# First loads on a second queue, earlier warm-up, and a last convolution in two parts: a GRU and two mixtures of experts in one kernel

## The chip, the cores and the metric

The kernel runs on one core of one Trainium2 chip. The metric is the device time of one execution in microseconds (us), lower is better. The time before is 495.34 us, the median of three runs (494.91 to 497.34).

## What is computed

The input x is 4 sequences of 256 time steps with 256 channels. Two layers follow each other; each adds its result to its input. Without the setup the reference is:

```
# layer 0: GRU over time, then a mixture of 8 experts (128 wide, top 2) and a shared expert
r = sigmoid(x_t @ W_ih_r + b + h @ W_hh_r + b);  z = sigmoid(... same with z)
n = tanh(x_t @ W_ih_n + b + r * (h @ W_hh_n + b));  h = (1 - z) * n + z * h
x = x + shared(hs) + sum_e down_e(silu(gate_e(p_e * hs)) * up_e(p_e * hs))
# layer 1: causal depthwise convolution over time, 4 taps, whose weight is the
# condition vector cond (4 x 256), then 8 small experts (16 wide, top 2 of a softmax)
c = conv1d(x, cond) + conv_b
x = x + sum_e gate_e(c) * up_e(silu(down_e(c)))
```

The GRU is serial: each of its 256 steps needs the one before. All data are float32.

## The kernel before

Time is cut into 8 chunks of 32 steps. With 4 sequences a chunk is 128 columns, and the 256 channels are two halves of 128 partitions. The five engines run programs of their own, written out by hand and joined by semaphores; there is no planner. Each program calls `run(c, gru, pre, moe0, moe1)` for c = 0 to 9. In `run(c)` the 32 GRU steps of chunk c stand in order, and behind each step, at step numbers written in the code, pieces of other work: the input projections of chunk c + 1 (`pre_rz` L752, `pre_in` L767), layer 0's experts of chunk c - 1 (`moe0_part`) and layer 1 of chunk c - 2 (`moe1_part`). Because an engine works in program order, a piece that waits holds up what stands behind it.

Chunk 7 has no GRU after it. In `run(8)` ("the tail"), `TAIL_STEPS` (33) step numbers carry layer 0's experts of chunk 7 (nine units u0 to u8, the shared one first) and, shifted by `moe1_step` to s - 6, layer 1 of chunk 6. A unit is gate and up on TensorE at 3u and 3u + 1 (L794, L798), a sigmoid on ScalarE (L434), two products on VectorE at 3u + 2 (L546, L557), a transpose on TensorE at 3u + 5 (L812), a copy on ScalarE (L444), and the down product at 3u + 8 (L821), summed into ps_moe0. At the last step number VectorE adds x (`x_res`, loaded by L340) and writes `x1` (L588). In `run(9)` only layer 1 of chunk 7 is left.

Layer 1 of a chunk is: convolution of `x1` on VectorE, four taps by two halves (`conv`, L600 and L604, at step numbers 0, 1, 6, 7); projection on TensorE (L837, 8 and 10); the largest logit and the ranks (L614 to L625, 12 and 13); three sigmoids on ScalarE (L452 to L456, 13); the softmax over the chosen (L629 to L647, 15 and 16); the gated activations (L653, 18); a transpose (L844, 19), a copy (L460), the up products of both halves (L849, 20 and 22), the sum with `x1` (L661, 24) and one store (L344). At 25, L664 copies the last 12 columns of `x1` in front as the next chunk's carry.

At the start SP issues six loads in this order: `small` (condition and biases), `z_bias_rows`, `x_pre`, two parts of `w_ih`, `w_hh`. GpSimd sets `ident`, `before` and `ones` and makes masks of the first two. TensorE waits for all five of these, runs four warm-up products (`keep_warm`, L878), then the biases of chunk 0 (`bias_part`, L738 and L740), `pre_rz` and `pre_in`. In chunk 0 `keep_warm` follows every GRU step but 27 and 28. `bias_part` is computed once more in chunk 0 behind steps 12, 14, 16 and 18, copied at 20 (L676) and used for all later chunks. Two further blocks of warm-up products stand in `run(9)` behind 7 (six) and 18 (seven). In the trace a product of this size shows as two records.

## Time and profile before

| what | value |
|---|---|
| median of three runs | 495.34 us (494.91 to 497.34) |
| the profiled execution's own time | 494.13 us |
| its span, first to last instruction | 492.1 us |
| mean granted TensorE clock | 1.000 |
| TensorE busy | 473.2 us (96%) |
| VectorE busy | 386.3 us (79%) |
| ScalarE busy | 204.9 us (42%) |
| GpSimd busy | 100.5 us (20%) |

The busy shares are means over three very different stretches: a head of 10.7 us up to the first GRU step, 256 GRU steps up to 465.1 us, and 27 us behind the last of them. The tables of the page don't separate these; the timeline of a window does.

### The profile page before, as it was taken

How to read it: one execution, taken by the hardware profiler on the slowest of the kernel's cores; microseconds unless marked ns; L12 is line 12 of the kernel's file. 1: busy time of each engine (PE TensorE's matmuls, PEld its weight loads, DVE VectorE, ACT ScalarE, POOL GpSimd, SP SyncE). 2: the span in 40 equal slices, each digit the busy share in tenths (PEclk: the TensorE clock that was granted, in tenths of full speed). 3: DMA queues.
4: the chain of work that ended last, by engine and by line, in shares of the span. 5: the costliest groups of instructions: out<-in, count | busy, mean ns of one | idle time of the engine just before them, and what ended most of it. 6: DMA issues, size and time to landing. Idle time of an engine off the chain costs nothing.

```text
span 492.1 us, 33277 instructions
## 1 busy us (share of the span) xinstructions
PE 473.2 (96%) x14670; PEld 368.1 (75%) x14670; DVE 386.3 (79%) x1710; ACT 204.9 (42%) x972; POOL 100.5 (20%) x521
## 2 busy tenths in 40 slices
PE   8999999999999999999999999999999999999897
PEld 6667767777787767777777877787777777777676
DVE  2666678777988789887889779887898778887775
ACT  2333344443444434444444444444344434444341
POOL 1222222222222222222222222222222222222100
PEclk9999999999999999999999999999999999999999
DMA  4122320000000000000000000000000000000000
GB/s 151 57 75 75 94 54 4 5 5 15 15 4 6 15 26 5 4 4 17 25 4 6 4 26 15 5 4 15 27 5 5 4 15 15 5 5 15 15 1 23
DMA packets 8258, 10.67 MB, mean 22 GB/s; under 512 B 1329, under 2 KB 6705, under 8 KB 8114
## 3 DMA queue, kind: packets, MB, share of 16 engines
q1 hardware_dynamic: 8114, 8.55, 5.7%
q8 instruction: 115, 1.88, 1.7%
q14 instruction: 29, 0.24, 0.2%
HBM read 7.50 MB, written 1.05 MB: 17 GB/s over the span
## 4 chain that ended last, share of the span: by engine, by line
PE 85%; DVE 10%; issue 2%; ACT 2%; POOL 0%; POOLq 0%; DVEq 0%
PE ps_r L728 19%; PE ps_z L728 11%; PE ps_hn L723 10%; PE ps_gu L798 8%; PE ps_moe L821 8%; PE ps_gu L794 7%; PE ps_r L708 6%; PE ps_gu L878 5%; PE ps_gi L752 3%; DVE ps_r L492 2%; DVE cand_in L494 2%; DVE ps_r L503 2%; DVE hid L519 2%; PE ps_t L812 2%; PE ps_z L708 2%
## 5 line engine op out<-in xcount | busy, mean ns | idle before, releaser
L373 POOL TENSOR_TENSOR hist<-hid,ones 128x8 f32<-128x8 f32 x256 | 53.5, 209 | 362.7 <-DVE hid L519 362.7
L403 ACT ACTIVATE ps_r<-ps_r 128x8 f32<-128x8 f32 x256 | 41.5, 162 | 205.4 <-DVE ps_r L492 204.9
L492 DVE STREAM_TRANSPOSE ps_r<-ps_r 128x64 f32<-128x64 f32 x256 | 67.5, 264 | 72.1 <-PE ps_r L728 70.0
L728 PE MATMUL ps_r<-w_hh,hid 128*8 128x64 f32 x4096 | 106.5, 221 | 12.0 <-DVE hid L519 10.4
L728 PE MATMUL ps_z<-w_hh,hid 128*32 128x64 f32 x4096 | 110.2, 224 | 0.0
L723 PE MATMUL ps_hn<-w_hh,hid 128*4 128x64 f32 x4096 | 104.1, 219 | 0.0
L728 PEld LDWEIGHTS ps_r<-w_hh,hid 128*8 128x8 f32 x4096 | 60.9, 94 | 53.3 <-DVE hid L519 37.7
L728 PEld LDWEIGHTS ps_z<-w_hh,hid 128*32 128x32 f32 x4096 | 88.4, 143 | 0.1
L494 DVE STREAM_TRANSPOSE cand_in<-ps_hn 128x64 f32<-128x64 f32 x256 | 76.2, 298 | 0.0
L723 PEld LDWEIGHTS ps_hn<-w_hh,hid 128*4 128x4 f32 x4096 | 70.3, 87 | 0.0
L508 DVE STREAM_TRANSPOSE ps_hn<-z_rows 128x64 f32<-128x64 f32 x256 | 66.5, 260 | 0.2
L503 DVE TENSOR_TENSOR_SCAN ps_r<-ps_r,cand_in 128x24 f32<-128x24 f32 x256 | 55.1, 215 | 8.8
L519 DVE TENSOR_TENSOR_SCAN hid<-ps_hn,hid 128x24 f32<-128x24 f32 x256 | 52.9, 207 | 10.6 <-ACT hid L409 0.4
L409 ACT ACTIVATE hid<-ps_r 128x8 f32<-128x8 f32 x256 | 47.4, 185 | 28.7 <-DVE ps_r L503 0.2
L406 ACT ACTIVATE z_rows<-ps_z 128x64 f32<-128x64 f32 x256 | 57.4, 224 | 2.1 <-PE ps_z L728 0.2
L370 POOL TENSOR_TENSOR hid<-hid,ones 128x8 f32<-128x8 f32 x256 | 57.2, 223 | 1.5 <-DVE hid L482 1.5
L821 PE MATMUL ps_moe<-hidden_c,down 128*128 128x128 f32 x288 | 50.4, 298 | 0.0
L794 PE MATMUL ps_gu<-gate_up,hist 128*128 128x256 f32 x132 | 45.9, 429 | 0.0
L798 PE MATMUL ps_gu<-gate_up,hist 128*128 128x256 f32 x132 | 45.8, 429 | 0.0
L878 PE MATMUL ps_gu<-ones,ident 128*128 128x256 f32 x122 | 39.6, 427 | 2.2 <-POOL before L359 2.2
L821 PEld LDWEIGHTS ps_moe<-hidden_c,down 128*128 128x128 f32 x288 | 37.6, 190 | 4.5
L708 PE MATMUL ps_r<-gi_rz,ident 128*8 128x64 f32 x1024 | 38.1, 220 | 0.6 <-DVE ps_hn L508 0.2
(115 smaller groups left out, 428.5 us busy)
## 6 DMA issues: line engine op xcount, KB each, us to landing
gate_up<-in_gu SPq DMA_DIRECT2D x8, 256.0 KB, 2.8
x_pre<-in_x_c SPq DMA_DIRECT2D x8, 128.0 KB, 2.1
down<-in_dn SPq DMA_DIRECT2D x8, 128.0 KB, 2.3
x_res<-in_x_c SPq DMA_DIRECT2D x8, 128.0 KB, 2.5
out_c<-out_sb SPq DMA_DIRECT2D x8, 128.0 KB, 1.8
w_hh<-in_w_hh SPq DMA_DIRECT2D x1, 768.0 KB, 6.5
w_ih<-in_w_ih SPq DMA_DIRECT2D x1, 512.0 KB, 4.2
w_ih<-in_w_ih SPq DMA_DIRECT2D x1, 256.0 KB, 4.2
```

What stands on the lines that cost most here:

```text
L492: nc.vector.transpose(turned_r[:, :], ps_r[:, 0:BLOCK]).then_inc(r_turned, 1)
L494: nc.vector.transpose(turned_slot(cand_in[:, 3 * HB * s:3 * HB * s + 3 * BLOCK], 3, 1), halves_of(ps_hn[:, 0:BLOCK])).then_inc(cand_parts, 1)
L503: nc.vector.tensor_tensor_scan(cand_out[:, :], cand_mul[:, :], cand_in[:, 3 * HB * s:3 * HB * (s + 1)], 0.0, ALU.mult, ALU.add).then_inc(a ...
L508: nc.vector.transpose(turned_slot(upd_mul[:, :], 3, 2), halves_of(z_rows[:, :])).then_inc(upd_parts, 1)
L519: nc.vector.tensor_tensor_scan(hid_part(s + 1, 0), upd_mul[:, at:at + 3 * HB], hid_part(s, 2), 0.0, ALU.mult, ALU.add).then_inc(h_ready, 1)
L708: last = nc.tensor.matmul(gate_round(ps, quad, steps), ident[:, B * steps * rnd:B * steps * (rnd + 1)], gate_cols(gi_rz, None, gate, quad) ...
L723: last = nc.tensor.matmul(gate_out(ps, quad), hid_cols(s, k), gate_cols(w_hh, k, gate, quad), start=(k == 0), stop=(k == HALVES - 1), skip ...
L728: last = nc.tensor.matmul(gate_round(ps, quad, steps), hid_in_round(s, k, steps), gate_cols(w_hh, k, gate, quad), start=False, stop=True, ...
L794: nc.tensor.matmul(gu_bank(u, gru)[:, 0:2 * I0], x[:, 0, :], gate_up[:, u, 0, :], start=True, stop=False)
L798: last = nc.tensor.matmul(gu_bank(u, gru)[:, 0:2 * I0], x[:, 1, :], gate_up[:, u, 1, :], start=False, stop=True)
L821: last = nc.tensor.matmul(ps_moe0[:, half * P:(half + 1) * P], down[:, u, half * P:(half + 1) * P], hidden0_c[u % 2][:, :], start=(u == 0 ...
L878: nc.tensor.matmul(bank[:, 0:P * blocks], ident[:, :], ones[:, 0:blocks, :], start=True, stop=True)
```

## The change

Five edits, none of which changes what is computed:

1. `small`, `z_bias_rows` and `x_pre` are issued by ScalarE at its start, no longer by SP ahead of the weights.
2. GpSimd sets `ones` first; TensorE starts its four warm-ups (now `ones` by `ones`) when that is done. One `keep_warm` is added between the biases and `pre_rz`.
3. Chunk 0: the bias products move to steps 2, 4, 6, 8 with no `keep_warm` behind them, their copy to step 10, and the eight `pre_rz` products to 10, 12, ..., 24 (were 20, 20, 21, ..., 26).
4. Chunk 7's convolution is split. The tail computes the part of x (the residual) at step numbers 6, 7, 9, 10, 12, 13, 15, 16 on VectorE into `y_last`; once the experts' sum is there, `conv_experts` adds the four taps of each half from PSUM, one half after the other, and only then is `x1` written. Layer 1 of chunk 6 is shifted two numbers later (s - 8), `TAIL_STEPS` is 34. The projection of each half waits for that half alone.
5. Chunk 7's up products go to two banks, and each half is added and stored by itself. The last two carry copies go. The warm-up blocks in `run(9)` have three and four products (were six and seven).

```diff
+        RES_AT, RES_CONV_AT = 3, (6, 7, 9, 10, 12, 13, 15, 16)
+        TAIL_STEPS = 3 * (UNITS - 1) + down_at(False) + 2
-            return s - 6 if moe0 and not gru else s
+            return s - 8 if moe0 and not gru else s
...
-            sp.dma_start(small[:, :, :], small_d).then_inc(loaded_small, 16)
-            sp.dma_start(z_bias_rows[:, :, :], bias_d).then_inc(loaded_small, 16)
-            sp.dma_start(x_pre[:, :, :], x_c[0]...).then_inc(x_pre_loaded, 16)
...
+                if moe1 and c - 2 == CHUNKS - 1:
+                    for half in range(HALVES):
+                        sp.wait_ge(out_ready, c - 1 + half)
+                        sp.dma_start(out_c[c - 2][:, half * P:(half + 1) * P], out_sb[:, half, :]).then_inc(stored, 16)
...
+            act.dma_start(small[:, :, :], small_d).then_inc(loaded_small, 16)
+            act.dma_start(z_bias_rows[:, :, :], bias_d).then_inc(loaded_small, 16)
+            act.dma_start(x_pre[:, :, :], x_c[0]...).then_inc(x_pre_loaded, 16)
             act.wait_ge(biases_ready, BIASES)
...
+                if not gru and s == RES_AT:
+                    dve.wait_ge(x_res_loaded, 16 * (q + 1))
+                    dve.wait_ge(x1_ready, q)
+                    nc.vector.tensor_copy(x_res[:, :, 0:CARRY], x1[:, :, P:P + CARRY]).then_inc(res_carried, 1)
+                if not gru and s in RES_CONV_AT:
+                    dve.wait_ge(res_carried, 1)
+                    conv_residual(*divmod(RES_CONV_AT.index(s), TAPS))
                 if s == (X1_AT if gru else TAIL_STEPS - 1):
                     dve.wait_ge(down_summed, UNITS * (q + 1))
+                    if not gru:
+                        for half in range(HALVES):
+                            for tap in range(TAPS):
+                                conv_experts(half, tap)
...
+            def conv_residual(half, tap):
+                src = x_res[:, half, B * tap:B * tap + P]
+                w = cond[:, half, tap:tap + 1]
+                if tap == 0:
+                    nc.vector.tensor_scalar(y_last[:, half, :], src, w, conv_b[:, half:half + 1], ALU.mult, ALU.add)\
+                      .then_inc(last_conv, 1)
+                else:
+                    dve.wait_ge(last_conv, TAPS * half + tap)
+                    nc.vector.scalar_tensor_tensor(y_last[:, half, :], src, w, y_last[:, half, :], ALU.mult, ALU.add)\
+                      .then_inc(last_conv, 1)
+            def conv_experts(half, tap):
+                dve.wait_ge(last_conv, CONV_OPS + TAPS * half + tap)
+                late = CARRY - B * tap
+                nc.vector.scalar_tensor_tensor(y_last[:, half, late:P], ps_moe0[:, half * P:(half + 1) * P - late],
+                                               cond[:, half, tap:tap + 1], y_last[:, half, late:P], ALU.mult,
+                                               ALU.add).then_inc(last_conv, 1)
...
-            FIRST_RZ_AT = (20, 20, 21, 22, 23, 24, 25, 26)
-            BIAS_AT = (12, 14, 16, 18)
+            FIRST_RZ_AT = (10, 12, 14, 16, 18, 20, 22, 24)
+            BIAS_AT = (2, 4, 6, 8)
-            LONE_WARM_UPS = {7: 6, 18: 7}
+            LONE_WARM_UPS = {7: 3, 18: 4}
-                    if gru and (moe0 or s not in IN_AT) and (s >= STEPS - 2 or not moe0):
+                    if gru and (moe0 or s not in IN_AT + BIAS_AT) and (s >= STEPS - 2 or not moe0):
...
+            pe.wait_ge(pool_const, 1)
+            for _ in range(WARM_UPS):
+                nc.tensor.matmul(ps_gu[:, 0:D], ones[:, 0, :], ones[:, :, :], start=True, stop=True)
             pe.wait_ge(pool_const, POOL_CONSTS)
-            for _ in range(WARM_UPS):
-                keep_warm()
             pe.wait_ge(biases_ready, BIASES)
...
+            keep_warm()
             pe.wait_ge(loaded_in_rz, 16)
```

## Rows read from the trace of the kernel before

**Rows 1.** The page: the span, and the chain that ended last, by engine.

```profile
span 492.1 us, 33277 instructions
PE 85%; DVE 10%; issue 2%; ACT 2%; POOL 0%; POOLq 0%; DVEq 0%
```

**Rows 2.** Timeline of the head: start us, us, engine, line, what, [idle before <-releaser].

```profile
0.80 1.28 ACT L395 ACT_TABLE_LOAD   x1 [0.80 <-PEq L962]
1.03 0.31 POOL L354 MEMSET ones<- 128x256 f32 x1
2.02 0.62 SPq L312 DMA_DIRECT2D w_ih<-in_w_ih  x1
2.16 3.78 PE L878 MATMUL ps_gu<-ones,ident 128*128 128x256 f32 x8 [2.16 <-POOL before L359]
3.77 0.20 ACT L395 ACTIVATE table_warm<-small 128x1 f32<-128x1 f32 x1 [1.69 <-DVE cand_in L484]
5.73 1.06 PE L738 MATMUL ps_gi<-ident,r_bias 128*128 128x128 f32 x4
7.58 2.05 PE L752 MATMUL ps_gi<-w_ih,x_pre 128*128 128x128 f32 x16
```

**Rows 3.** The page's DMA issues: KB each, us from issue to landing.

```profile
w_hh<-in_w_hh SPq DMA_DIRECT2D x1, 768.0 KB, 6.5
```

**Rows 4.** Stretch, us, busy PE, PEld, DVE, ACT, POOL (instructions), clock, DMA share, GB/s.

```profile
12.47:37.24 24.77, 23.34 (x768) 16.03 (x768) 16.17 (x70) 7.99 (x42) 5.23 (x28) 1.00 0.22 67
37.24:57.17 19.93, 19.84 (x632) 14.60 (x636) 13.28 (x56) 6.28 (x33) 4.10 (x22) 1.00 0.25 79
49.93:51.69 1.76, 1.72 (x61) 1.25 (x53) 1.16 (x5) 0.57 (x3) 0.38 (x2) 1.00 0.08 30
```

**Rows 5.** Timeline of the tail, 469 to 482 us.

```profile
469.02 0.59 DVE L600 TENSOR_SCALAR y<-x,small 128x128 f32<-128x128 f32 x2
...
471.25 0.35 DVE L546 SCALAR_TENSOR_TENSOR act_gate<-ps_hn,probs,sig_gate 128x128 f32<-128x128 f32 x1 [0.46 <-ACT sig_gate L434]
...
471.90 1.13 DVE L604 SCALAR_TENSOR_TENSOR y<-x,small,y 128x128 f32<-128x128 f32 x4
...
473.09 0.50 PE L837 MATMUL ps_moe<-proj,y 128*128 128x136 f32 x2
...
473.86 0.59 PE L798 MATMUL ps_z<-gate_up,hist 128*128 128x256 f32 x2
...
474.49 0.37 ACT L434 ACTIVATE sig_gate<-ps_z,probs 128x128 f32<-128x128 f32 x1 [1.43 <-PE ps_z L798]
...
474.89 0.35 DVE L546 SCALAR_TENSOR_TENSOR act_gate<-ps_z,probs,sig_gate 128x128 f32<-128x128 f32 x1 [1.21 <-ACT sig_gate L434]
...
475.54 0.16 DVE L614 TENSOR_REDUCE top<-ps_moe 128x1 f32<-128x8 f32 x1
...
477.19 0.19 DVE L629 RECIPROCAL sig_dn<-sig_dn 128x8 f32<-128x8 f32 x1
...
478.24 0.35 DVE L546 SCALAR_TENSOR_TENSOR act_gate<-ps_hn,probs,sig_gate 128x128 f32<-128x128 f32 x1
...
479.23 0.33 PE L844 MATMUL ps_moe<-ident,gated 128*128 128x128 f32 x1 [0.25 <-DVE gated L653]
...
480.58 1.24 PE L821 MATMUL ps_moe<-hidden_c,down 128*128 128x128 f32 x8
```

**Rows 6.** Timeline of the end, chunk 7's layer 1.

```profile
482.84 1.66 DVE L604 SCALAR_TENSOR_TENSOR y<-x,small,y 128x128 f32<-128x128 f32 x6
484.55 0.73 PE L837 MATMUL ps_moe<-proj,y 128*128 128x136 f32 x4
487.43 0.29 DVE L653 TENSOR_TENSOR gated<-act,gate 128x128 f32<-128x128 f32 x1
488.14 0.27 PE L844 MATMUL ps_moe<-ident,gated 128*128 128x128 f32 x1
489.98 0.34 SPq L344 DMA_DIRECT2D out_c<-out_sb  x1
```

More of the change, by code:

```diff
@@ L91, in build @@
         x_pre = sb("x_pre", [P, HALVES, P])
-        x_res = sb("x_res", [P, HALVES, P])
+        x_res = sb("x_res", [P, HALVES, CARRY + P])
         x1 = sb("x1", [P, HALVES, CARRY + P])
@@ L180, in build @@
         conv_step = sem("conv_step")
+        last_conv = sem("last_conv")
+        res_carried = sem("res_carried")
         proj1_summed = sem("proj1_summed")
@@ L339, in run @@
                         sp.wait_ge(x1_ready, c - 1)
[L340 removed]
+                    sp.dma_start(x_res[:, :, CARRY:CARRY + P], x_c[c - 1].rearrange("p (c t) -> p c t", c=HALVES))\
                       .then_inc(x_res_loaded, 16)
[L342 removed]
+                if moe1 and c - 2 == CHUNKS - 1:
+                    for half in range(HALVES):
+                        sp.wait_ge(out_ready, c - 1 + half)
+                        sp.dma_start(out_c[c - 2][:, half * P:(half + 1) * P], out_sb[:, half, :]).then_inc(stored, 16)
+                elif moe1:
                     sp.wait_ge(out_ready, c - 1)
@@ L347, in _ @@
             iterations(run)
-            sp.wait_ge(stored, 16 * CHUNKS)
+            sp.wait_ge(stored, 16 * (CHUNKS + 1))
         @block.gpsimd
         def _(pool):
+            nc.gpsimd.memset(ones[:, :, :], 1.0).then_inc(pool_const, 1)
             nc.gpsimd.memset(ident[:, :], 0.0).then_inc(pool_const, 1)
             nc.gpsimd.memset(before[:, :, :], 1.0).then_inc(pool_const, 1)
-            nc.gpsimd.memset(ones[:, :, :], 1.0).then_inc(pool_const, 1)
             pool.wait_ge(pool_const, 3)
@@ L605, in conv @@
                           .then_inc(conv_step, 1)
+            def conv_residual(half, tap):
[14 more added lines that the diff above has]
+                                               ALU.add).then_inc(last_conv, 1)
             def moe1_part(q, s):
-                if s == 0:
+                last_chunk = q == CHUNKS - 1
+                if s == 0 and not last_chunk:
                     dve.wait_ge(x1_ready, q + 1)
-                if s in (0, 1, 6, 7):
+                if s in (0, 1, 6, 7) and not last_chunk:
                     conv(q, (0, 1, 6, 7).index(s))
@@ L656, in moe1_part @@
                       .then_inc(gated1_ready, 1)
-                if s == 24:
+                if s == 24 and last_chunk:
+                    for half in range(HALVES):
+                        dve.wait_ge(moe1_summed, q + 1 + half)
+                        if half == 0:
+                            dve.wait_ge(stored, 16 * q)
+                        nc.vector.tensor_tensor(out_sb[:, half, :], (ps_moe1, ps_t)[half][:, 0:P],
+                                                x1[:, half, CARRY:CARRY + P], ALU.add).then_inc(out_ready, 1)
+                elif s == 24:
                     dve.wait_ge(moe1_summed, q + 1)
@@ L662, in moe1_part @@
                                             x1[:, :, CARRY:CARRY + P], ALU.add).then_inc(out_ready, 1)
-                if s == 25:
+                if s == 25 and q < CHUNKS - 2:
                     nc.vector.tensor_copy(x1[:, :, 0:CARRY], x1[:, :, P:P + CARRY]).then_inc(carried, 1)
@@ L829, in moe1_part @@
                     k = (8, 10).index(s)
+                    source = y
+                    if q == CHUNKS - 1:
+                        source = y_last
+                        pe.wait_ge(last_conv, CONV_OPS + TAPS * (k + 1))
+                    elif k == 0:
+                        pe.wait_ge(conv_step, CONV_OPS * (q + 1))
                     if k == 0:
-                        pe.wait_ge(conv_step, CONV_OPS * (q + 1))
                         placed = min(q + 3, CHUNKS)
@@ L836, in moe1_part @@
                             pe.wait_ge(out_ready, q)
-                    last = nc.tensor.matmul(ps_moe1[:, 0:E1 * I1 + E1], y[:, k, :], proj1[:, k, :], start=(k == 0),
+                    last = nc.tensor.matmul(ps_moe1[:, 0:E1 * I1 + E1], source[:, k, :], proj1[:, k, :], start=(k == 0),
                                             stop=(k == HALVES - 1))
@@ L848, in moe1_part @@
                         pe.wait_ge(gated1_c_ready, q + 1)
-                    last = nc.tensor.matmul(ps_moe1[:, half * P:(half + 1) * P], up1[:, half * P:(half + 1) * P],
-                                            gated1_c[:, :], start=(half == 0), stop=True, skip_group_check=True)
-                    if half == HALVES - 1:
+                    split = q == CHUNKS - 1
+                    into = ps_t[:, 0:P] if split and half == 1 else ps_moe1[:, half * P:(half + 1) * P]
+                    last = nc.tensor.matmul(into, up1[:, half * P:(half + 1) * P], gated1_c[:, :],
+                                            start=(half == 0 or split), stop=True, skip_group_check=True)
+                    if split or half == HALVES - 1:
                         last.then_inc(moe1_summed, 1)
             RZ_AT = (2, 4, 6, 12, 14, 16, 18, 24)
-            FIRST_RZ_AT = (20, 20, 21, 22, 23, 24, 25, 26)
-            BIAS_AT = (12, 14, 16, 18)
+            FIRST_RZ_AT = (10, 12, 14, 16, 18, 20, 22, 24)
+            BIAS_AT = (2, 4, 6, 8)
             IN_AT = (27, 27, 28, 28)
```

12 lines of the change are left out of this document (5 added, 7 removed).

## The prediction, written before the changed kernel ran

> **What bounds the kernel now.** I read the page's chain of waits first: 85% of it is TensorE and 10% VectorE [rows 1]. TensorE isn't at its peak, though. The timeline of any GRU step shows it waiting for the state and then running a fixed set of small products, and the busy time by stretch puts a step at 24.77 / 14 = 1.77 us [rows 4]. The change leaves a GRU step as it is. So what can move is the head (10.7 us), what rides on the steps of chunk 0, the tail of chunk 7's experts and the end. For these I read the timelines [rows 2, 5, 6], asking at each instruction which wait ended last. The whole change touches some 40 of 492.1 us, and 0.5% is 2.5 us, which is about what a measurement of this kernel can tell from no change.
>
> **Head (edits 1 and 2).** TensorE starts at 2.16, released by the last mask [rows 2]. `ones` takes 0.31 us to set; as the first memset at about 0.80 it is ready at 1.11, and TensorE starts near 1.15: 1.0 us sooner. The eight warm-up records take 3.78 us, 0.47 each, and the four bias records of 128 columns 1.06, while the 16 records of `pre_rz` take 2.05, 0.13 each. So TensorE is at the lower of its levels (1.2 GHz) up to some point shortly after 7.58 and at 2.4 GHz behind it, 5 to 6 us after its first product. If that distance stays, the rise also comes 1.0 sooner; the added `keep_warm` (two records: 0.94 at the low level, half of that at the high one) then falls on the rise and costs about 0.4. Net 1.0 - 0.4 = 0.6 sooner. The other inputs: SP spends from 0.80 to 2.02 on three issues [rows 2]; without them every weight is issued 1.2 sooner. `w_hh` is issued two 0.62 issues behind 2.02, at 3.3, and lands 6.5 later [rows 3] at 9.8; then at 8.6, ahead of a first GRU step at about 10.0. The biases are ready at 3.77 now, needed at 1.15 + 3.78 = 4.93. Bounds: if TensorE's level rises at the same moment as now, the gain is 0.1; if it rises earlier still, TensorE could be 1.2 sooner, where the weights' landing stops it; if the biases come late (a rival below), it is a loss of up to 0.3. I take -0.6.
>
> The Trainium skill (TensorE: Matmul & The Clock Gate, "What's actually happening") says that the monitor behind this clock runs freely and isn't reset by the kernel's start, so that the moment of the rise varies between executions. One trace can't show this. By that rule the head's gain would be a spread over the bounds above and not one number. The same skill (DMA: Bandwidth & Descriptors, "Issuing engines are not separate DMA queues") says that a second issuing engine saves only the sequencer's time; the trace agrees that there is such a time, the 1.2 us above, and I count no bandwidth.
>
> **Chunk 0 (edit 3).** Steps 1 to 14 take 1.77 each. The next eleven take 19.93 instead of 11 x 1.77 = 19.47 [rows 4]: 0.46 of surplus, where a bias product of one row and a warm-up, or two `pre_rz` products and a warm-up, or one of them with an input round, are too long for TensorE's gap. A step with one `pre_rz` and a warm-up but no input round takes 1.76 (49.93 to 51.69), so the new even places cost nothing. The biases without a warm-up are shorter than that. Copying the biases at step 10 fits VectorE's gap as it did at 20. -0.45, with bounds -0.5 and +0.1 (the copy may stick out by a tenth).
>
> **Tail (edit 4).** Eight more operations of VectorE stand in its program. Independent operations of this kind follow each other by 0.26 (four in 1.13, with 0.35 for the last), dependent ones by 0.35 + 0.03. The walk, against [rows 5]:
> - At 469.02, where the old convolution starts, stand two residual taps, the second dependent: 0.37 + 0.27, then u2's two products (0.38 + 0.27), then six operations (old taps 0 and 1, residual taps 2 and 3) at 0.26. u3 starts at 471.9. Before: 471.25, after an idle 0.46 for its sigmoid.
> - Two residual taps (0.64), then u4 at 473.2, then six operations; the old convolution's last ends at 475.25. Before it ended at 471.90 + 1.13 = 473.03.
> - TensorE's projection L837 of chunk 6 waits for that. It now stands behind u5's gate and up, which end at 474.2 (transpose of u3 at 472.7, then 0.16 + 0.45 + 0.86). So TensorE stands still for 1.1 and has both done at 475.6; before it had them at 473.86 + 0.43 = 474.3. +1.35, and the queue behind it (transposes, down, u6's gate and up) moves with it: u6's products start at 477.9.
> - The ranks (from 475.54) filled the idle 1.2 us ahead of u6. They are now behind u6, and ScalarE's three sigmoids, which need them, stand ahead of u7's sigmoid. u7's products start at 479.75 instead of 478.24: +1.5.
> - The softmax, 1.05 from 477.19 to 478.24, was ahead of u7 and is now ahead of u8 (481.45), and the gated activations are behind u8, done at 482.4. The transpose L844 starts at 482.45 instead of 479.23: +3.2. TensorE waits for it with nothing before it in order but finished work.
> - Then up (after a copy of 0.28), transpose, down, up, down: 2.35. The experts' sum is there at 484.8; before at 480.58 + 1.24 = 481.82.
> So +2.95. Upper bound +3.6 (`x_res` now lands in 512-byte rows, and the carry copy at number 3 may wait for it). Lower bound 0, if all of it hid. Nearest to the rows is the walk itself, which moves only instructions that the trace shows; I take it.
>
> **End (edits 4 and 5).** Before, sum and convolution take from 481.82 to 484.50, 2.68, and the projection 0.73 [rows 6]. Now eight dependent operations at 0.375 (three pairs are a little narrower), 3.0, and then only the second half's projection, 0.50 as for a pair that waited [rows 5]: 3.6 against 3.46 with the hops, +0.15. Writing `x1` (0.4) lies beside that projection. L844 ended at 488.41, 0.69 behind the gated activations (487.72), because the 14 records of seven warm-ups stood in front; one that only waits for them takes a hop of 0.05 and 0.33 [rows 5]. Eight records (0.235 each, half of the 0.47 above) end 1.9 us after the projection, while the gated activations come 2.4 after it (487.72 against 485.28). -0.3. The store: the second half's sum ends about when the whole did, and SP issues it right behind the first half's 0.34; being half as long it lands perhaps 0.15 sooner. Together -0.3; bounds -0.6 and, by the clock rival, +1.7.
>
> **Sum.** -0.6 - 0.45 + 2.95 - 0.3 = +1.6 us. Against the profiled execution (494.13, span 492.1 and 2.0 around it) that is 495.7. The median of the runs, 495.34, is 1.2 above the profiled one; I predict for the median: 496.9 us.
>
> **Rivals.**
> - *The tail hides it.* VectorE has idle 0.46 and 1.21 there [rows 5], and more around u7 and u8, so eight operations (2.3 us) might fit. Against it: the idle lies in other places than the operations, and TensorE's projection waits in order. Time: 495.34 - 0.6 - 0.45 - 0.3 = 494.0, not slower. Chance 0.2.
> - *The small loads come late.* ScalarE's table load is at 0.80 for 1.28 us, far ahead of the activation behind it (3.77) [rows 2]; if the three issues fall behind it, or the small transfers share the queues with 512 KB of weights, the biases come 1.3 to 2.3 later (the first is the table load, the second adds 1 us for the shared queues, an estimate), at 5.1 to 6.1 against the 4.93 at which TensorE wants them. Price up to 0.9 from the head's gain: 497.8. Chance 0.14.
> - *The clock falls at the end, slower than before.* TensorE stands still 1.1 us at the projection, over 1 at L844, and about 1.1 between the two halves' projections, with fewer warm-ups. If the level falls to 1.2 GHz there, the projection, the transpose and the up products (0.5, 0.33 and 0.71) cost about 0.75 more, by the ratio of 1.06 to 0.73 for four records [rows 2, 6]; the eight warm-up records take 3.8 instead of 1.9, end behind the 2.4 us of the softmax and hold up L844 by 1. Price 1.7: 498.6, slower by 0.66%. It decides once the level has fallen ahead of the second block of warm-ups. For it: the last 10 us are already the least busy. Against: in GRU steps TensorE also waits, and the granted clock stays 1.00 [rows 4]. Chance 0.12.
>
> **How the numbers follow.** Forecast 0.5, rivals 0.46, something else 0.04. The forecast's own range is 495.6 to 498.1. Reaching to the first rival on one side and most of the third on the other gives 494.2 to 498.4. Slower by over 0.5% (497.8): most of the clock rival, part of the late loads, and a tenth of the forecast, 0.2. Faster by over 0.5% (492.9) needs every lower bound at once: 0.03. Within: 0.77.
>
> **What would show it.** Head: first GRU product near 10.1, not 10.7. Chunk 0: 25 steps from step 1 in 44.25, not 44.70. Tail: a TensorE idle of about 1.1 us in front of L837, released by the old convolution, and one of over 1 us in front of L844; experts' sum 19.7 us behind the last GRU update, not 16.7. End: L844 0.4 behind the gated activations. If TensorE doesn't idle at L837, the walk is wrong and the time is near 494.

## The result, and the profile of the changed kernel

The changed kernel takes 501.98 us (median of 5, 497.46 to 503.17), the kernel before beside it 495.68 (5, 494.91 to 497.34): a ratio of 1.0105, 95% interval 1.0072 to 1.0138. It is 1% slower. The forecast was 496.9 with a range of 494.2 to 498.4, so the sign of its sum was right and its size was not.

The profiled execution of the changed kernel is its fastest, 497.46 us, with a span of 495.7; that of before took 494.13 with 492.1. So there are two differences to explain: 3.3 us between the two profiled executions, and a further 3 between those and the medians. The two traces show the first and only experiments bear on the second.

The page of the changed kernel, as in [rows 1]:

```profile
span 495.7 us, 33256 instructions
PE 83%; DVE 12%; issue 3%; ACT 2%; POOL 0%; POOLq 0%; DVEq 0%; ACTq 0%
```

VectorE has gained two points of the chain and "issue" one.

Three marks cut the traces: the start of VectorE's first state update (`hid`, L519 before, L527 after), that of the last one, and the moment when the experts' sum of chunk 7 is complete.

| stretch, us | before | after | difference | forecast |
|---|---|---|---|---|
| head, up to the first update | 12.21 | 11.79 | -0.42 | -0.6 |
| 255 steps up to the last update | 452.73 | 453.46 | +0.73 | -0.45 |
| tail, up to the experts' sum | 16.88 | 20.05 | +3.17 | +2.95 |
| end, up to the span's end | 10.26 | 10.40 | +0.14 | -0.3, with the line below |
| outside the span | 2.05 | 1.76 | -0.29 | |

The head's timeline, answering [rows 2]; the last column in brackets is the idle time before and who ended it:

```profile
0.80 0.31 POOL L357 MEMSET ones<- 128x256 f32 x1 [0.29 <-POOLq L1017]
1.16 3.61 PE L966 MATMUL ps_gu<-ones 128*128 128x256 f32 x8 [1.16 <-POOL ones L357]
1.21 0.74 ACTq L399 DMA_DIRECT2D z_bias_rows<-in_bias  x1
2.36 1.28 ACT L403 ACT_TABLE_LOAD   x1 [2.36 <-issue]
4.17 0.41 DVE L482 TENSOR_TENSOR z_bias<-z_bias_rows 1x256 f32<-1x256 f32 x1 [1.94 <-DMA z_bias_rows<-in_bias]
5.48 0.68 PE L785 MATMUL ps_gi<-ident,r_bias 128*128 128x128 f32 x4 [0.70 <-issue]
7.26 1.95 PE L799 MATMUL ps_gi<-w_ih,x_pre 128*128 128x128 f32 x16
```

TensorE starts 1.00 sooner, as forecast, but the bias rows land so late that VectorE begins with them at 4.17 (before: 2.52), and TensorE stands still for 0.70 in front of the biases: the rival of the late small loads. In return its clock had already risen to the upper level at 5.48: four bias records take 0.68, before 1.06. The trace also holds clock records, of which the first begins at the rise: at 4.47 here, at 7.21 in the trace of before.

The tail's timeline, answering [rows 5]:

```profile
472.25 0.35 DVE L554 SCALAR_TENSOR_TENSOR act_gate<-ps_hn,probs,sig_gate 128x128 f32<-128x128 f32 x1
...
475.04 0.61 DVE L623 SCALAR_TENSOR_TENSOR y<-x,small,y 128x128 f32<-128x128 f32 x2
...
475.71 0.50 PE L888 MATMUL ps_moe<-proj,y 128*128 128x136 f32 x2 [1.02 <-DVE y L623]
...
478.30 0.35 DVE L554 SCALAR_TENSOR_TENSOR act_gate<-ps_r,probs,sig_gate 128x128 f32<-128x128 f32 x1 [1.73 <-ACT sig_gate L442]
...
478.95 0.16 DVE L654 TENSOR_REDUCE top<-ps_moe 128x1 f32<-128x8 f32 x1
...
480.21 0.35 DVE L554 SCALAR_TENSOR_TENSOR act_gate<-ps_hn,probs,sig_gate 128x128 f32<-128x128 f32 x1 [0.38 <-ACT sig_gate L442]
...
481.91 0.34 DVE L554 SCALAR_TENSOR_TENSOR act_gate<-ps_gu,probs,sig_gate 128x128 f32<-128x128 f32 x1
...
482.56 0.28 DVE L693 TENSOR_TENSOR gated<-act,gate 128x128 f32<-128x128 f32 x1
...
482.90 0.33 PE L895 MATMUL ps_moe<-ident,gated 128*128 128x128 f32 x1 [1.12 <-DVE gated L693]
```

Read it from below: TensorE waits 1.12 us for the gated activations, which stand behind u8 (481.91); u8 stands behind the softmax, and that behind u7 (480.21) and the ranks (from 478.95), which stand behind u6 (478.30); u6 waited 1.73 us for its sigmoid, whose products stood in TensorE's queue behind L888; and L888 waited 1.02 for the old convolution, whose last pair starts at 475.04.

The end, answering [rows 6]:

```profile
485.34 3.01 DVE L642 SCALAR_TENSOR_TENSOR y_last<-ps_moe,small,y_last 128x116 f32<-128x116 f32 x8
488.41 0.50 PE L888 MATMUL ps_moe<-proj,y_last 128*128 128x136 f32 x2 [1.02 <-DVE y_last L642]
488.74 1.89 PE L931 MATMUL ps_gu<-ones,ident 128*128 128x256 f32 x8
490.73 0.22 DVE L687 TENSOR_SCALAR gate<-chosen,total 128x8 f32<-128x8 f32 x1
491.43 0.29 DVE L693 TENSOR_TENSOR gated<-act,gate 128x128 f32<-128x128 f32 x1 [0.47 <-DVE gate L687]
491.78 0.33 PE L895 MATMUL ps_moe<-ident,gated 128*128 128x128 f32 x1 [1.14 <-DVE gated L693]
```

The transpose L895 now follows the gated activations by 0.35 (before 0.71), but these wait 0.47 for nothing that the profile shows; before, they stood 0.10 behind their predecessor.

### The profile page after: what moved, and what is told of

Same layout as the page of the kernel before. It is cut to its first block, busy times and chain, and to the rows that moved or that the text cites. A ratio compares the mean times of both kernels' runs of the same rounds, so it can differ in the third digit from the quotient of the medians.

```text
span 495.7 us, 33256 instructions
## 1 busy us (share of the span) xinstructions
PE 471.0 (95%) x14652; PEld 365.0 (74%) x14652; DVE 388.9 (78%) x1718; ACT 204.2 (41%) x972; POOL 99.8 (20%) x521
## 4 chain that ended last, share of the span: by engine, by line
PE 83%; DVE 12%; issue 3%; ACT 2%; POOL 0%; POOLq 0%; DVEq 0%; ACTq 0%
PE ps_r L775 19%; PE ps_z L775 11%; PE ps_hn L770 10%; PE ps_gu L845 8%; PE ps_moe L868 7%; PE ps_gu L841 7%; PE ps_r L755 6%; PE ps_gu L931 3%; PE ps_gi L799 3%; DVE ps_r L500 2%; DVE cand_in L502 2%; DVE ps_r L511 2%; DVE hid L527 2%; PE ps_t L859 2%; PE ps_z L755 2%
## 5 line engine op out<-in xcount | busy, mean ns | idle before, releaser
L527 DVE TENSOR_TENSOR_SCAN hid<-ps_hn,hid 128x24 f32<-128x24 f32 x256 | 52.9, 207 | 10.4 <-DVE ps_hn L516 0.2
L755 PEld LDWEIGHTS ps_r<-gi_rz,ident 128*8 128x8 f32 x1024 | 16.3, 87 | 27.7 <-ACT hid L417 20.6
```

Source lines behind the costliest of these rows:

```text
L527: nc.vector.tensor_tensor_scan(hid_part(s + 1, 0), upd_mul[:, at:at + 3 * HB], hid_part(s, 2), 0.0, ALU.mult, ALU.add).then_inc(h_ready, 1)
L755: last = nc.tensor.matmul(gate_round(ps, quad, steps), ident[:, B * steps * rnd:B * steps * (rnd + 1)], gate_cols(gi_rz, None, gate, quad) ...
```

## The experiments

"The stretch" below is the time from the start of the last state update to the span's end: 27.13 us before, 30.45 in the changed kernel. "First update" is the moment at which the first state update starts. Both come from one trace of each kernel.

### The parts alone

`again` is the changed kernel once more. `head_only` is the kernel before with edits 1 and 2, `chunk0_only` with edit 3, `tail_only` with edits 4 and 5; their diffs are the parts of the diff shown. All four ran on one chip with 27 executions of the kernel before.

> The changed kernel once more, unchanged. Its profiled execution took 497.46 (span 495.7), its other four 501.9 to 503.2 (spans 500.2 to 501.4): some 4.5 us are in none of the traces read so far. Theory A (two modes of the head: TensorE's level rises late in most executions, so that early GRU steps are longer than 1.77): a trace of about 500 has the extra time before 40 us. Theory B (instruction supply: the profiled execution already has TensorE idle by 'issue' within GRU steps 201, 203, 226, 228, 230, which cost 1.1 us; in most executions there are more of them): steps longer than 1.77 scattered over the run. Time by both: 501 to 503 in most executions.

> Before with edits 1 and 2 alone (loads on ScalarE, ones first, early warm-ups, one more keep_warm). By the two profiles the head gains 0.4 us: 495.3 or so. Theory A: this edit makes the second mode, and most executions take 4 to 5 us more, near 500. Theory B: the head has no part in it, 495.3.

> Before with edit 3 alone (bias products at 2 to 8 with no warm-up behind them, projections at even steps, bias copy at 10). By the profiles -0.15 to -0.45: 495.3. A variant of theory A: the four steps without a warm-up let TensorE's level fall or keep it from rising in some executions, then near 500. Theory B: 495.3.

> Before with edits 4 and 5 alone (split convolution, shift by 8, split store, fewer warm-ups at the end). By the walk +2.95 in the tail and about -0.1 at the end: 498.5. Theory A: no second mode, 498.5 in all executions. A third theory C (the end: fewer warm-ups and gaps, TensorE's level falls there in most executions): 500 or more.

| kernel | median, us | ratio, 95% | mean less the mean before | first update | stretch |
|---|---|---|---|---|---|
| again | 500.63 | 1.0089 (1.0056 to 1.0122) | +4.5 | 12.08 | 30.45 |
| head_only | 495.99 | 1.0012 (0.9984 to 1.0040) | +0.8 | 12.07 | 27.13 |
| chunk0_only | 495.59 | 1.0008 (0.9981 to 1.0035) | +0.1 | 14.12 | 27.14 |
| tail_only | 499.59 | 1.0072 (1.0045 to 1.0100) | +3.6 | 14.31 | 30.47 |

By means the parts add up to 0.8 + 0.1 + 3.6 = 4.5, which is the whole; that they meet so well is partly luck, since each interval reaches about 1.4 us to either side. Only the loss of edits 4 and 5 is clear of noise. No gain of the head shows, but the interval of `head_only` holds the -0.6 of the forecast as well as a loss of 2. The stretch repeats to within 0.02 us in kernels with the same tail; the first update doesn't repeat, though `chunk0_only` and `tail_only` have the head of before.

No theory was met as it stood. `again` was expected at 501 to 503 in most executions; two of six are there, and its traced execution (498.40) is again one of the shorter. The strong form of the head's theory, most executions of `head_only` near 500, is refuted: six lie at 494.65 to 496.10 and four at 498.00 to 499.55. `tail_only` was expected at 498.5 in all executions and scatters from 497.25 to 501.23, about a median of 499.59. The first comparison showed +6.3 between the medians and this one +4.9, so over 1 us of the first is scatter.

### The tail taken apart

`shift6` is the changed kernel with layer 1 of chunk 6 back at s - 6; `shift8_alone` is the kernel before with nothing but that shift and two more step numbers; `interleaved` is the changed kernel with `conv_experts` called tap by tap with the halves alternating.

```diff
# shift6
-            return s - 8 if moe0 and not gru else s
+            return s - 6 if moe0 and not gru else s
# shift8_alone, from the kernel before
-        TAIL_STEPS = 3 * (UNITS - 1) + down_at(False) + 1
+        TAIL_STEPS = 3 * (UNITS - 1) + down_at(False) + 3
-            return s - 6 if moe0 and not gru else s
+            return s - 8 if moe0 and not gru else s
# interleaved
-                        for half in range(HALVES):
-                            for tap in range(TAPS):
+                        for tap in range(TAPS):
+                            for half in range(HALVES):
                                 conv_experts(half, tap)
```

> The changed kernel with layer 1 of chunk 6 back at s - 6 in the tail; the eight residual operations stay where they are. Read: the stretch from the last GRU update to the end of the span, 27.1 to 27.2 us in both traces without edits 4 and 5 and 30.4 to 30.5 in the three with them. Theory 1 (the shift by two numbers costs more than the operations: TensorE's projection stands behind u5's gate and up, and the softmax behind u7): walked through, the residual operations alone delay the convolution of chunk 6 by 1.25, so 28.7. Rival (the eight operations are the price, the shift is innocent): 30.4 again.

> The kernel before with the shift to s - 8 alone (TAIL_STEPS is 35, since the carry copy, kept here, must precede the last x1), no split convolution. Theory 1: the old convolution ends at about 474.7 on the clock of the trace before instead of 473.0, then the same disorder of ranks and softmax: +2.2 to +2.6, so 29.4 to 29.8. Rival: 27.2 to 27.4.

> The changed kernel with the eight expert taps alternating between the halves, so that an operation no longer waits for the one right before it. In the changed kernel they take 3.01 us, 0.375 each. Theory (dependence costs 0.11 each): 8 x 0.265 + 0.09 = 2.2, the second projection follows the first, and the stretch after the last update falls by 0.6 to 0.7, to 29.8. Rival (reading PSUM sets the pace of 0.375, not the wait): no change, 30.4.

Each of the three is one execution, so only its stretch is read and not its time. `shift6`: 495.11 us, stretch 28.48; forecast 28.7. So of the 3.3 us that the stretch grew, the shift is worth 2.0 and the rest, the eight residual operations with 0.1 of the end, 1.3. `shift8_alone`: 500.20 us, stretch 30.72, above the forecast of 29.4 to 29.8, and in this trace the clock fell (granted 0.51 in 485 to 488 us). What stands ahead of that fall shows the shift by itself:

```profile
484.18 0.33 PE L844 MATMUL ps_moe<-ident,gated 128*128 128x128 f32 x1 [1.12 <-DVE gated L653]
```

The last update is at 467.43, so the transpose stands 16.75 behind it, and 14.29 before. With nothing of the new convolution in it, the shift alone costs 2.5 us, within the 2.2 to 2.6 expected; the remaining 1.1 of the tail's growth comes with the fall.

`interleaved`: 496.71 us, stretch 30.48 where 29.8 was expected. The eight operations did take 2.11 us instead of 3.01, since no operation waits for its predecessor. The 0.9 gained there were lost ahead of them, where the experts' sum came 20.97 behind the last update instead of 20.05, as the busy time by stretch shows (us, then PE, PEld, DVE, ACT, POOL busy, granted clock, DMA share, GB/s):

```profile
479.00:482.00 3.00, 1.76 (x11) 1.12 (x9) 2.51 (x14) 1.25 (x6) 0.00 (x0) 1.00 0.00 0
482.00:485.00 3.00, 2.48 (x13) 2.29 (x14) 0.43 (x2) 0.55 (x2) 0.00 (x0) 0.74 0.02 5
485.00:488.00 3.00, 3.00 (x13) 2.39 (x12) 2.53 (x10) 0.00 (x0) 0.00 (x0) 0.69 0.13 44
```

TensorE is busy 1.76 of 3 us ahead of the fall, with the wait of 1.12 at L895 across its end; then the granted clock is 0.74 and 0.69, the means of stretches in which it was partly at full speed and partly at half. By the clock records it falls at 483.43, 1.27 behind the end of that wait; in `shift8_alone` at 485.06, 0.88 behind the end of the same wait (L844). The rival of the clock exists, but it is an event of single executions: the traces of the changed kernel, `again` and `tail_only` have the same wait of 1.12 and no fall behind it. And it sits around the experts' sum, not at the end where I had put it.

### A tail without the loss

`hidden_residual` is the changed kernel with the shift at s - 6, alternating halves, warm-up blocks of four and four, and the residual operations where the trace of before had VectorE idle:

```diff
-            RES_AT, RES_CONV_AT = 3, (6, 7, 9, 10, 12, 13, 15, 16)
+            RES_AT, RES_CONV_AT = 3, (9, 15, 15, 16, 16, 27, 31, 31)
```

> The changed kernel with s - 6, alternating expert taps, and the residual operations only where VectorE was idle in the trace before: one behind u2, four behind u4, one behind u8, two behind the sum of chunk 6's output; four warm-ups at 7 in run(9) instead of three. Theory: the experts' sum is not delayed (16.9 us behind the last update), the end gains 0.9 (convolution 2.2 instead of 2.7 and projection, L844 0.3 sooner): 26.2 to 26.6 for the stretch, and a time about 1 us under the kernel before, 494.7, if the head and chunk 0 do nothing. Rival (any operation added to the tail's VectorE costs its full 0.26): 2.1 more.

The stretch is 26.38, as forecast (26.2 to 26.6), 0.75 below before. In TensorE's timeline neither pair of the projection waits, and the wait at the transpose is 0.25 instead of 1.12:

```profile
477.46 0.50 PE L889 MATMUL ps_moe<-proj,y 128*128 128x136 f32 x2
478.66 0.39 PE L889 MATMUL ps_moe<-proj,y 128*128 128x136 f32 x2
483.60 0.33 PE L896 MATMUL ps_moe<-ident,gated 128*128 128x128 f32 x1 [0.25 <-DVE gated L694]
```

(L889 and L896 are L888 and L895 here; the last update is at 469.32, so the projection stands 8.14 behind it, and 10.46 in the changed kernel.) The experts' sum comes 16.9 us behind the last update, as before the change. The median, though, is 496.63 (10 executions, 493.16 to 498.80) beside 495.27: ratio 1.0000 (0.9967 to 1.0032). The loss of 4 to 5 us is gone; the gain of 1.1 (0.75 and 0.3 outside the span) doesn't show, nor is it excluded. This trace's first update is at 15.62, 3.8 later than in the changed kernel's profiled execution, with the same head.

### The head by itself

Four kernels leave out everything but the head and GRU steps 0 to 3, and end with a constant block of stores: with the head of before (`head_before`), of the changed kernel (`head_both`), with edit 2 alone (`head_warm`), and `head_both` with two further warm-up products ahead of the biases (`head_filled`):

```diff
             pe.wait_ge(pool_const, POOL_CONSTS)
+            for _ in range(2):
+                keep_warm()
             pe.wait_ge(biases_ready, BIASES)
```

> The head of the kernel before and GRU steps 0 to 3, nothing behind them but a constant block of stores; all other work is left out. Read: the spread of the spans over the executions. In whole kernels the first GRU update starts at 12.2 in two traces of this head and at 14.1 to 14.3 in two others, in which the projections still run at the lower level of TensorE's clock. Theory (two moments of the rise): two clusters of spans about 2 us apart. Rival (the 2 us come from the load of whole kernels, not from the clock): one cluster.

> The same with edits 1 and 2. Whole kernels with this head show the first update at 11.8 to 12.1 in five traces and at 15.6 in one. Theory: again two clusters, 0.1 to 0.4 below and 1.3 to 1.5 above those of head_before, about 3.7 apart, with the upper one in a third to a half of the executions, so a median that is no better. Rival: all executions at the lower cluster, and edit 1 and 2 gain 0.3.

> The same with edit 2 alone (ones first, warm-ups from 1.16, one more keep_warm), the small loads back on SP in front of the weights, so that the biases are ready at 3.8 and TensorE has no gap of 0.8 between 4.95 and 5.76. Theory (the gap puts the rise off): the upper cluster moves down by 1 us or more or is rarer than in head_both. Rival (only the moment of the first product counts): as head_both.

> head_both with two more warm-ups in the gap, so that TensorE works from 1.16 on without one (they cost up to 1.8 us at the lower level, of which 0.8 is the gap). Theory: the upper cluster nears the lower one. Rival: head_both plus 0.2 to 1.0 everywhere.

| kernel | spans of its executions, us | mean |
|---|---|---|
| head_before | 25.4, 23.6, 23.1, 22.4, 23.2, 22.7 | 23.4 |
| head_both | 24.9, 25.1, 24.9, 22.9, 22.7, 22.7 | 23.9 |
| head_warm | 24.6, 22.7, 22.5, 22.4, 22.9, 24.6 | 23.3 |
| head_filled | 23.5, 23.4, 23.0, 23.6, 24.2, 24.5 | 23.7 |

Each scatters over 1.5 to 3 us, more than the heads differ, so this doesn't rank them. What it shows is the scatter itself, in the shortest program that has it; two of them show the two groups that were expected (`head_both` 22.7 to 22.9 and 24.9 to 25.1, `head_warm` 22.4 to 22.9 and 24.6). The four traces differ by when TensorE's rate doubles: the 16 records of `pre_rz` take 3.78 us in `head_before`, 2.85 in `head_both`, 3.06 in `head_warm` and 1.95 in `head_filled`, and the clock records put the rise at 11.61, 10.26, 10.21 and 5.90. The idle time in front of the biases was only 0.16 in `head_both`: in so short a program the bias rows were ready at 3.79, not at 4.08 to 4.45 as in the full kernels, so the wait under suspicion was hardly in it. For this part the experiment was a miss. The full kernels with the new head say more: with 0.76 to 0.82 of idle time in front of the biases the rise was early in three traces (`again`, `head_only`, `shift6`) and late in two (`hidden_residual`, `after_warm`), so that idle time alone doesn't decide it.

### What was still open: the median 4.5 us above the trace

`old_head` is `hidden_residual` with edits 1 and 2 taken back; `old_head_warm` is that with the warm-up blocks of the end at six and seven products; `after_warm` is the changed kernel with those blocks:

```diff
-            LONE_WARM_UPS = {7: 3, 18: 4}
+            LONE_WARM_UPS = {7: 6, 18: 7}
```

> The kernel hidden_residual with edits 1 and 2 (the head) taken back: head of the kernel before, chunk 0 of the changed kernel, the tail with the residual taps hidden, the shift back at s - 6, the expert taps alternating between the halves. Nothing is left out of the computation. Theory (the head's edits cost on average because the rise of TensorE's clock is more often late behind them, a first GRU update at 15.6 us; before 12.2 or 14.2): the stretch behind the last GRU update stays at 26.4 us (before 27.16), 0.8 less, 0.3 less around the span, and chunk 0 0.1 to 0.4 less, so the median is 494.3 to 495.0, ratio 0.997 to 0.999, and the spread of the runs narrower than that of hidden_residual (493.16 to 498.80). Rival (the head makes no difference, what scatters lies in the GRU steps and the tail): the median is that of hidden_residual, 496.6, ratio 1.000.

> The kernel old_head with the warm-up blocks of the end back at six and seven products (old_head: four and four). Nothing is left out. Theory of the clock (the shortened blocks let TensorE fall to its lower level at the end in some executions): the mean granted clock is 0.999 to 1.000 in every execution, and the median is 0.3 to 0.8 us below old_head's, though the stretch behind the last update is 0 to 0.4 longer in an execution in which the clock doesn't fall. Rival (it is the idle time at the projection in the tail, which only the old convolution's place causes, or chance): no difference in the clock, and the median 0 to 0.4 above old_head's.

> The changed kernel with the warm-up blocks of the end at six and seven products (changed kernel: three and four). Nothing is left out. Theory of the clock: if the shortened blocks are what lets the granted clock fall (mean 0.993 to 0.997 in some executions of the changed kernel), it stays at 0.999 to 1.000 here and the median is about 0.5 us below the changed kernel's 500.6 to 502.0, although L895 waits up to 0.4 us for the longer second block. Rival 1 (the idle in the tail, over 1 us at L888, is what lets it fall, with the blocks as they are): the clock falls here in as many executions, and the median is 0 to 0.4 above. Rival 2 (the surplus of the changed kernel's median over its profiled execution, 4.5 us, is the head's late clock rise): the median stays at 500.6 to 502.5 in either case.

| kernel | median, us (executions) | ratio, 95% | first update | stretch |
|---|---|---|---|---|
| after_warm | 500.50 (6) | 1.0076 (1.0046 to 1.0105) | 15.36 | 31.57 |
| old_head | 494.47 (12) | 0.9970 (0.9944 to 0.9996) | 13.97 | 26.39 |
| old_head_warm | 493.80 (5) | 0.9934 (0.9905 to 0.9964) | 11.95 | 26.75 |

The trace of `after_warm` is what the profiled execution of the changed kernel wasn't: one of 501.89 us, from the middle of the scatter. It differs from that trace in the head and the tail above all. TensorE in its head:

```profile
1.16 3.78 PE L966 MATMUL ps_gu<-ones 128*128 128x256 f32 x8 [1.16 <-POOL ones L357]
5.71 1.19 PE L785 MATMUL ps_gi<-ident,r_bias 128*128 128x128 f32 x4 [0.77 <-issue]
8.99 3.62 PE L799 MATMUL ps_gi<-w_ih,x_pre 128*128 128x128 f32 x16
```

Every record up to the end of `pre_rz` has the duration of the lower level: 1.19 for the biases (0.68 in the other trace), 3.62 for `pre_rz` (1.95). The first update comes at 15.36 instead of 11.79: +3.57. In its tail:

```profile
486.21 0.33 PE L895 MATMUL ps_moe<-ident,gated 128*128 128x128 f32 x1 [1.11 <-DVE gated L693]
...
487.40 1.07 PE L868 MATMUL ps_moe<-hidden_c,down 128*128 128x128 f32 x4
...
488.69 1.06 PE L868 MATMUL ps_moe<-hidden_c,down 128*128 128x128 f32 x4
...
489.54 3.33 PE L931 MATMUL ps_gu<-ones,ident 128*128 128x256 f32 x12
...
496.22 0.33 PE L895 MATMUL ps_moe<-ident,gated 128*128 128x128 f32 x1
```

Just over one microsecond behind the end of the wait at L895 the clock falls (487.27), and the last down products take 1.07 and 1.06 for four records (0.61 in the changed kernel's trace), and the experts' sum is 21.18 us behind the last update instead of 20.05: +1.13. The level is back within the first warm-up block (12 records in 3.33; at full speed they take 2.75 in `old_head_warm`). With the steps between (453.21, -0.25) that is 3.57 + 1.13 - 0.25 = +4.45 of the 4.43 between 497.46 and 501.89. This is one execution against one; how often either part occurs, it doesn't say.

So the longer warm-up blocks didn't keep the clock here: it fell ahead of the first of them, and the mean clock is 0.997 in two of the six executions. At the end they neither cost nor gained (10.40 in both). For the changed kernel that speaks against the theory of the shortened blocks, whose sign was to be a clock of 0.999 to 1.000 throughout. The median decides nothing: 500.50 lies at the lower end of the 500.5 to 502.5 expected if the head's late rise is what lifts it, and also where the other theory put it, 0.5 below 500.6 to 502.0.

`old_head` met its expectation for the median (494.3 to 495.0) and the ratio, not for a narrower scatter (492.60 to 497.92). It lies in two groups, seven executions at 492.60 to 494.61 and five at 496.31 to 497.92, and the profiled one, 497.13, is of the upper, with a first update at 13.97 and 3.69 us of excess in the GRU steps. `old_head_warm` is the fastest kernel measured, faster than before by 0.66% (0.36 to 0.95) and than the changed kernel by more. Its stretch is 0.36 longer than that of `old_head`, as expected of blocks that the second transpose has to pass. Its mean clock is 0.999 or 1.000 in all five executions, that of `old_head` 0.998 in six of twelve; half speed in the last 2 us alone would give that (an estimate: 0.5 x 2 / 495 = 0.002). So where the waits of the tail are gone, the shorter blocks may be what lets the clock fall, but five executions and overlapping intervals don't show it.

## Why the prediction was wrong, by its own steps

The walk through the tail held, and with it the sign. The step that failed is the sum, by its first term: the head stands in it as one number, -0.6 with a loss of at most 0.3, taken from one trace, and the two differences of that trace are then laid on a median. The runs show two outcomes in its place: with the new head the first update comes 0.1 to 0.4 sooner than in the trace of before or 3.1 to 3.4 later. In the one trace from the middle of the scatter (`after_warm`, 501.89) the late rise is worth 3.57 us and a fall of the clock in the tail, which the prediction kept out of its sum as a rival, 1.13. How much each adds to the median on average isn't shown.

**Head.** A gain near the one I bet on is in the trace (-0.42 for -0.6), though its distance isn't: the clock rose 3.3 us after TensorE's first product, not 5 to 6, which made up for the rival that came true too: ScalarE's second issue took 0.74, the rows landed 1.6 later than before, TensorE idled 0.70. What failed is "the rise comes 1.0 sooner" as one number from one trace. The head has two outcomes. With the old one the first update is at 11.95 to 12.21 (before, `shift8_alone`, `old_head_warm`) or at 13.97 to 14.31 (`chunk0_only`, `tail_only`, `old_head`); with the new one at 11.8 to 12.1 (five traces) or at 15.36 and 15.62 (`after_warm`, `hidden_residual`). Against before's 12.2 the new head gains 0.1 to 0.4 in the good outcome. In the bad one it is 1.1 to 1.6 later than the old head's bad one, and 3.1 to 3.4 later than before's trace, whose outcome was good. `head_only` is +0.8 in the mean, with an interval from a gain to a loss. I had written that by the free-running monitor of the Trainium skill (TensorE: Matmul & The Clock Gate, "What's actually happening") the gain would be a spread; the traces agree with a moment of the rise that varies from execution to execution, but not with the half microsecond to either side that the same section of the Trainium skill gives it: the rises of one head lie 4 us and more apart. By the clock records it comes at 6.56 to 7.21 or 10.97 to 11.70 with the old head, and at 4.47 to 5.56 or 12.82 and 13.31 with the new one. I then left the sum at one number and the bound at +0.3, where it should have been +1.6 if both heads are late, and +3.4 against a trace whose own rise was early. That two rises rather than a continuum are seen may be the small number of traces: the short kernels have rises at 10.21 and 10.26 too.

**Chunk 0.** In the trace 25 steps from step 1 take 44.53 us, forecast 44.25, before 44.69. The four long steps 17, 19, 21 and 24 (1.85 to 1.92) are gone as forecast. Step 16 takes 2.07, because one set of 16 `ps_z` records took 0.77 there instead of 0.43; without that 0.30 the figure is 44.23. What failed is a step that the text takes without saying so: that the profiled execution of before is typical. It had no such interruption in chunk 0, while all twelve other full traces have one or more of 0.1 to 0.95 us there, between steps 5 and 30. Step 16 may be more than chance: it is long (1.89 to 2.09) in four of the nine traces with edit 3 and in none of the four without, which no run takes further. Over all 255 steps the trace has +0.73 for -0.45. On average the 0.45 drown: `chunk0_only` is +0.1, within its interval.

**Tail.** The walk was right at nearly every instruction. Less the 0.31 by which the last update is later, u3 starts at 471.94 (forecast 471.9), the old convolution ends at 475.34 (475.25), u6 starts at 477.99 (477.9), u7 at 479.90 (479.75), u8 at 481.60 (481.45), L895 at 482.59 (482.45), and the sum is there at 484.99 (484.8). TensorE idles 1.02 at L888 (1.1) and 1.12 at L895 (over 1). Total +3.17 for +2.95. One reading of it was wrong without harm: the walk has both halves of the projection done at 475.6, but the second half stands apart from the first, at 474.29 before and at 477.03 now. The rival that the tail hides it is refuted. `shift6` adds what the walk didn't separate: 2.0 of it is the shift by two numbers, without which `hidden_residual` does the same split.

**End.** Sum to projection: 3.61 against 3.46, the +0.15 forecast. L895 behind the gated activations: -0.36, forecast -0.3. The two halves' store: -0.02 inside the span and -0.29 outside, forecast -0.15. Not forecast: the stall of 0.47 in front of the gated activations, +0.37. Together -0.15 with what lies outside the span, for -0.3.

**The clock rival.** Right in kind, wrong in place: price 1.1 for 1.7, and where a trace shows the fall (`after_warm`, `interleaved`, `shift8_alone`), it follows the wait of 1.12 in the tail and is over before the second block of warm-ups. I gave it 0.12, with "the granted clock stays 1.00 in GRU steps" against it; those steps have waits of a few tenths, not two of over 1 us. Of the 11 executions of the changed kernel (`again` among them) five have a mean clock of 0.993 to 0.997, and so have three of ten of `tail_only`; in the kernel before, run beside each of these kernels, in `head_only` and in `chunk0_only` every execution has 0.999 or 1.000. So no such fall was seen without edits 4 and 5 or a part of them. But two of ten executions of `hidden_residual`, in which the waits of the tail are gone (one of 1.14 at the end stays), have 0.994 and 0.995, so the waits of the tail aren't the only cause. And the falls don't explain the median: the five executions with one average 501.0 us, the six without 500.8.

**From the trace to the median.** Head, 25 steps of chunk 0, and tail were right to 0.3 us each in the trace, and the whole was off by 5 because I laid the difference of two profiled executions on a median. In means over one chip it is: head +0.8 for -0.6, chunk 0 +0.1 for -0.45, tail and end +3.6 for +2.65, sum +4.5 for +1.6. By these numbers half of the miss is the head, but each has an interval of about 1.4 us to either side, so only the sum is clear of its forecast.

What stays open: why VectorE stands still for 0.47 in front of L693, and what interrupts TensorE in the GRU steps. The first is in all nine traces with the new end and in none of the four with the old one, so it belongs to the program and not to the execution. The code of these two operations is unchanged.

The traces hold a lead for both that no run tests: the transfers of the kind "instruction" in section 3 of the page. Those on queue q8 start every 3.2 to 6.2 us. In the GRU steps of the thirteen full traces TensorE has 22 idle times of over 0.1 us that end in "issue" (up to 0.72), and all 22 end 2.2 to 2.7 us behind the start of such a transfer. On queue q14 there is one transfer 0.64 to 0.72 us behind the start of the last gated activations in all nine traces with the 0.47, and none in the last 10 us of the four others. So it may be that the engines wait for their instructions there.

## What to carry to other kernels

Before moving a piece of an in-order program "a little later", follow it to the wait that ends on it: two step numbers cost 2.0 to 2.5 us here, because a projection was put behind other queued work and the softmax behind further units, while the same eight operations placed in idle time that the trace showed cost nothing in the tail. Where a start-up phase or a clock has two outcomes, one trace gives one of them: take the scatter of the executions shown as a sign of it (494.91 to 497.34 was one), cost both outcomes, and forecast the mix. A new long wait of TensorE may cost more than its own length: behind the wait of 1.12 us the clock fell in three of six traces, at a price of 0.9 to 1.1 us each.

## What the runs showed of the hardware

- TensorE's rate at the start doubles at a moment between 4.5 and 13.3 us into the execution, and the same head shows both early and late cases. The granted clock in the views by stretch reads 1.00 there at either rate, because the trace's first clock record begins only at the rise; the durations tell (128x128 records: 16 in 1.95 or 3.62 us).
- In the tail, where the granted clock does fall in the records (0.51 to 0.92 by stretches of 3 us), it came 0.9 to 1.3 us behind the end of a wait of TensorE of 1.12 us (`shift8_alone`, `after_warm`, `interleaved`), and in some executions only; the down products took 1.06 instead of 0.61.
- Dependent operations of VectorE on 128 columns from PSUM follow each other by 0.375 us, alternating independent ones by 0.26: 3.01 against 2.11 for eight.
- Three small loads issued by ScalarE beside SP's weights: the bias rows were ready at 4.08 to 4.45 us in the full kernels, by SP ahead of the weights at 2.52 to 2.75. The issue of the one-row load took 0.74 (0.32 on SP), and the table load came 1.6 later, behind the issues. That a second issuing engine brings no bandwidth (the Trainium skill, DMA: Bandwidth & Descriptors, "Issuing engines are not separate DMA queues") agrees with this.
- TensorE is interrupted inside a step with nothing to wait for, for example step 14 of `again` (the timeline of that stretch):

```profile
36.27 0.28 PE L775 MATMUL ps_z<-w_hh,hid 128*32 128x64 f32 x3
37.20 0.47 PE L775 MATMUL ps_z<-w_hh,hid 128*32 128x64 f32 x13 [0.65 <-issue]
```

The step took 2.72 us instead of 1.77. Over the 255 steps the excess above 1.77 was 1.4 to 4.1 us, by execution; before's trace, with 1.4, was among the luckiest, with that of `interleaved`.
